# A graph-attention and expert kernel: TensorE's chunk loop written out, ScalarE's loop made twice as long

## What was changed

TensorE's loop over 7 turns becomes straight-line code: 21 chunks with constant buffer numbers and semaphore targets. ScalarE's loop takes 3 turns of six chunks, and three more chunks are written out behind it. The order of the instructions on each engine and every wait stay as they were.

```diff
@@ TensorE @@
                     eng.wait_ge(s_fw, FW)
-                    with eng.Fori(0, TURNS) as i:
+                    for i in range(TURNS):
                         for b in range(DEPTH):
                             chunk(i * DEPTH + b, b)
                     chunk(NC - 1, 0, True)
@@ ScalarE @@
-                    with eng.Fori(0, TURNS) as i:
-                        for b in range(DEPTH):
-                            chunk(i * DEPTH + b, b)
+                    with eng.Fori(0, TURNS // 2) as i:
+                        for b in range(2 * DEPTH):
+                            chunk(i * (2 * DEPTH) + b, b % DEPTH)
+                    for b in range(DEPTH):
+                        chunk((TURNS - 1) * DEPTH + b, b)
                     chunk(NC - 1, 0, True)
```

## What the kernel has to compute

```python
# x [3750,256] f32; 60000 edges sorted by dst; 8 relations, 4 heads of 64; 8 experts, top 2
feat_all = einsum('ni,rhid->rnhd', layernorm(x), conv_weights)
feat_src_e = feat_all[edge_type, src]
feat_dst_e = feat_all[edge_type, dst]
el = sum(feat_src_e * attn_l[edge_type], -1)
er = sum(feat_dst_e * attn_r[edge_type], -1)
e = leaky_relu(el + er, 0.2)
ex = exp(e - segment_max(e, dst)[dst])
alpha = ex / segment_sum(ex, dst)[dst]
x = x + segment_sum(alpha[..., None] * feat_src_e, dst) + h_bias
t = layernorm(x)
p = softmax(t @ router_w.T); rw, re = top_k(p, 2); rw = rw / rw.sum(-1)
combine[n, re] = rw
y = t
for k in range(8):
    y = y + combine[:, k:k+1] * (gelu(t @ w1[k] + b1[k]) @ w2[k] + b2[k])
out = x + y
```

## Where the time went without the edit

| what | value |
|---|---|
| median of 3 runs | 1170.03 us |
| the profiled execution | 1171.73 us, span 1169.9 us |
| busy: PE / DVE / ACT / POOL | 1019.7 / 785.1 / 493.0 / 597.0 us |
| the chain that ended last | PE 63%, "issue" 4% |
| instruction DMA queues q8 and q14 | 59 and 86 packets, 1.67 MB |
| starts of turns 2 to 7: PE idle in the stretches 446.6-449.8, 556.4-560.0, 663.9-667.2, 770.0-773.2, 878.0-881.8, 983.9-987.1 us | 3.2 to 3.8 us each |
| the same place ahead of chunk 22: stretch 1092.4-1094.6 us | 2.2 us |
| granted TensorE clock behind three of them (449.8-453.8, 560.0-565.6, 773.2-780.7 us) | 0.50, 0.70, 0.54 |
| granted TensorE clock at 1094.5-1105.9 us | 1.00 |

### Its profile

How to read it: one execution, slowest core, us unless ns; L and a number is a source line. 1 busy time by engine, 2 the same in 40 slices (tenths; PEclk the granted TensorE clock), 3 DMA queues, 4 the chain that set the end, 5 groups by cost and what they waited for, 6 DMA issues and landing times.

```text
span 1169.9 us, 20772 instructions
## 1 busy us (share of the span) xinstructions
PE 1019.7 (87%) x4654; PEld 749.9 (64%) x4655; DVE 785.1 (67%) x2139; ACT 493.0 (42%) x1472; POOL 597.0 (51%) x610
## 2 busy tenths in 40 slices
PE   7798999997024897999899899979998998999898
PEld 3355455553012685878687687858786886778687
DVE  6947499997057666676766776676767667765552
ACT  5355322222030554355553545443555536354532
POOL 1123000001678777777877677677758776750000
PEclk9999999999557898999999999989999998999999
DMA  8655667675393343344343334333433433380000
GB/s 282 181 175 198 199 219 260 237 265 179 96 259 102 98 117 101 100 112 124 84 119 101 95 94 116 109 93 98 116 90 86 123 96 94 93 99 4 12 10 7
DMA packets 74368, 147.52 MB, mean 126 GB/s; under 512 B 23258, under 2 KB 48000, under 8 KB 70896
## 3 DMA queue, kind: packets, MB, share of 16 engines
q0 software_dynamic: 25664, 71.30, 24.2%
q1 hardware_dynamic: 34127, 42.60, 11.4%
q10 hardware_dynamic: 14432, 31.95, 7.7%
HBM read 105.77 MB, written 40.05 MB: 125 GB/s over the span
## 4 chain that ended last, share of the span: by engine, by line
PE 63%; issue 4%; POOL 2%; DVE 2%; ACT 1%; DMA 0%; ACTq 0%; DVEq 0%; POOLq 0%
PE psh L1033 22%; PE ph L1073 18%; PE py L1087 18%; POOL G_second L957 2%; PE psW L1107 1%; PE psW L1123 1%; DVE G_first L1392 1%; PE psW L1116 1%; PE psS L1053 1%; ACT G_second L1259 1%; PE psW L1102 0%; PE psS L1040 0%; DMA G_second<-node_rows,ir 0%; ACT G_first L1211 0%; PE psS L1056 0%
## 5 line engine op out<-in xcount | busy, mean ns | idle before, releaser
L515 PE MATMUL psf<-wsb,xnT 128*128 128x512 f32 x480 | 233.3, 613 | 1.0 <-DMA wsb<-_L_gnn_conv_weights_dram 1.0
L1073 PE MATMUL ph<-hacc,w1s 128*128 (+1 forms) x960 | 228.2, 383 | 1.7 <-issue 1.7
L1087 PE MATMUL py<-w2s,hT 128*128 128x256 f32 x960 | 224.4, 379 | 0.0
L957 POOL DMA_INDIRECT G_third<-node_rows,ir x168 | 196.3, 1169 | 49.8 <-issue 48.4
L1415 DVE SCALAR_TENSOR_TENSOR xo<-py,comb,xo 128x256 f32 (+1 forms) x240 | 105.3, 479 | 166.3 <-PE py L1087 159.8
L1227 ACT ACTIVATE hT<-ph,b1s 128x256 f32<-128x256 f32 x240 | 100.2, 468 | 233.3 <-PE ph L1073 233.3
L1087 PEld LDWEIGHTS py<-w2s,hT 128*128 128x128 f32 x960 | 182.5, 190 | 24.7
L1073 PEld LDWEIGHTS ph<-hacc,w1s 128*128 128x128 f32 x960 | 176.8, 190 | 30.7 <-issue 9.0
L957 POOL DMA_INDIRECT G_second<-node_rows,ir x168 | 169.3, 1008 | 49.4 <-issue 47.1
L957 POOL DMA_INDIRECT G_first<-node_rows,ir x168 | 168.6, 1004 | 49.1 <-issue 45.4
L1033 PE MATMUL psh<-G_first,OH 128*128 128x260 f32 x384 | 112.8, 447 | 36.3 <-issue 29.2
(11 more groups left out here) (249 smaller groups left out, 1242.7 us busy)
## 6 DMA issues: line engine op xcount, KB each, us to landing
node_rows<-fsb ACTq DMA_DIRECT2D x24, 1040.0 KB, 4.7
dlb<-slot_targets SPq DMA_DIRECT2D x33, 512.0 KB, 4.3
node_rows<-fsb ACTq DMA_DIRECT2D x5, 1024.0 KB, 6.5
residual_rows<-xt SPq DMA_DIRECT2D x5, 768.0 KB, 4.6
xin<-residual_rows SPq DMA_DIRECT2D x15, 256.0 KB, 3.6
out_dram<-xo SPq DMA_DIRECT2D x14, 256.0 KB
xt<-in_x_dram SPq DMA_DIRECT2D x4, 768.0 KB, 6.3
G_first<-node_rows,ir POOLq DMA_INDIRECT x192
```

The lines of the kernel that those rows point to most:

```text
L515: mm = eng.matmul(feature_bank(t, c)[:, :], xnT[:, t % TR, k, :], wsb[:, k, 2 * c:2 * c + 2, :].rearrange("p r d -> p (r d)"), start=(k == ...
L957: eng.indirect_dma_start(G[q // 2][:, q % 2 * HALF + j, :], None, feat_rows, bass.IndirectOffsetOnAxis(ap=ir2[:, q, j:j + 1], axis=0))\
L1073: mm = eng.matmul(ph[e % 2][:, hh * J * P:(hh + 1) * J * P] .rearrange("p (j n) -> p j n", j=J), w1s[:, k, e, hh * P:(hh + 1) * P], hacc[: ...
L1087: mm = eng.matmul(py[e % 2][:, j * D:(j + 1) * D], hT[:, e % 2, hh, j, :], w2s[:, hh, e, :], start=(hh == 0), stop=(hh == KD - 1))
```

## Expected

TensorE's nearly unbroken matmul chain was taken to bound the second stage. Idle time (10 us) and clock gave 21 us together, less 2 us for ScalarE's jumps and other limits: 19 us, 1151 us, between 1143 and 1162.

## On the chip

Run time went down by 0.75%.

The changed kernel takes 1162.48 us (median of 5 runs, 1159.55 to 1163.92) against 1171.91 us (5 runs) of the kernel before: ratio 0.9925, 95% interval 0.9904 to 0.9946. It is faster by 0.75%, about half of the 19 us forecast, and the time lies just above the range. The profiled executions have spans of 1159.0 and 1169.9 us, 10.9 us apart.

A forecast was written before the change was run, and what follows sets the result against it.

The forecast's parts named there:

- TensorE's jump back: At six starts of turns in the second stage: the jump and code reload cost TensorE 1.1 to 1.7 us each.
- the shorter wait would leave the clock alone: Matmuls on G_first: busy 112.8 us against 99.2 at G_second's rate; 13.6 us to go, 3 of them left to chunk 0.
- The idle term: TensorE's "issue" ahead of G_first, 29.2 us against 6.2 ahead of G_second: 10 of the 23 us go.
- this limit: At ScalarE's two remaining jumps, TensorE meets its late slots near slot 20, losing 1 to 2 us each time.
- The prediction's rival: Straight-line code, read once, stalls each of 22 chunks a further 1.5 us: 1184 us; slower was given 0.05.

## Looking back

### Why the prediction was wrong

The kernel became faster by 9.4 us (1171.91 to 1162.48 us, ratio 0.9925), where 19 us and 1151 us were forecast, with a range of 1143 to 1162. The direction and the cause of the gain were right; the size was twice too large, mostly because the clock did not follow the shorter wait.

**The main cause of the gain, as forecast: TensorE's jump back is gone.** The wait ahead of a turn's first chunk was 3.2 to 3.7 us and is 2.1 us at all six starts; what is left is the wait for ScalarE's copy and VectorE's first multiply. The first chunks of turns 2 to 7 take 103.5 us together in place of 118.3, while the chunks between them take 527.6 against 527.5. With TensorE's program alone written out the kernel took 1163.71 us (ratio 0.9918); with ScalarE's loop alone lengthened 1171.88 us (0.9998). The page "Runtime: NRT & Kernel Launch" of the Trainium skill, section "Instruction fetch mechanics", says that a taken branch whose target is not at hand makes the engine wait for its code to be fetched; the trace agrees as far as it goes, with 1.53 to 2.10 us of unexplained wait behind VectorE's multiply at the six jumps and 0.43 to 0.52 us where there is none. The fetch itself was not looked at there.

**The step that failed most: that the shorter wait would leave the clock alone.** The prediction credited 10.6 us to it, on a single place, the start of chunk 22, where a wait of 2.1 us was followed by a granted clock of 1.00. Four of the measured kernels have TensorE's program written out and that same wait at seven places each, the six starts of turns and the start of chunk 22. There the clock fell to the lower level (1.2 of 2.4 GHz, seen as a mean of 0.81 over 8.95 us) behind 15 of 28. In the changed kernel it fell behind four of seven, chunk 22 among them. The busy time of the matmuls on G_first, the buffer of a turn's first chunk, fell by 5.1 us (112.8 to 107.7) in place of 10.6. With 12 matmuls whose result nothing reads put into the gap, the granted clock was 1.00 over the same stretches at 14 of 14 places in two kernels, so it is the idle time there that lets it fall. The page "TensorE: Matmul & The Clock Gate" of the Trainium skill, section "Part 1: The HAM clock gate", says that the gate goes by how busy the array has lately been; the trace agrees with that. What makes one wait of 2.1 us cost the clock and the next one not was not tested.

**The idle term was too large.** 10 us of TensorE's idle time ahead of the matmuls on G_first were forecast to go, 7.8 us went (36.3 to 28.5). The six waits at the starts of turns themselves fell by 7.6 us, from 20.1 to 12.5; the forecast had also counted idle time that stands elsewhere in these chunks. At turn 3 a new wait came: ScalarE still jumps back there, waits 3.4 us ahead of its work where it waits 1.9 us without the jump, and copies finished sums out only behind them; TensorE waits 1.9 us for that copy, and the first chunk gained 0.4 us (18.5 to 18.1). With ScalarE's program written out too it took 16.6 us. The prediction had this limit, 1 to 2 us at each of the two starts where ScalarE still jumps, and took 2 us off in all. The size was about right: without ScalarE's jumps the first chunks of turns 3 and 5 took 1.5 and 0.7 us less (16.6 and 16.5 against 18.1 and 17.2). The thing named was wrong: it expected slots 20 to 23 to be late, and at turn 3 it was the release of a PSUM bank. At turn 5 no wait for ScalarE shows in the changed kernel, where the clock had fallen; with the clock full TensorE waited 0.35 us for ScalarE's exp for the next chunk, which stands behind its eight slots, and the chunk took the same 17.2 us. At turn 2 TensorE waits for VectorE's logits, the attention scores of the next chunk, and these wait for gathered rows (0.8 us, and 2.45 us once the clock was held up).

**A cost that the sum did not have.** The prediction's rival was that straight-line code stalls on code not yet there, at 1.5 us for every chunk. That did not come: the middle chunks are unchanged. But one unexplained wait came at the end: TensorE's first expert matmul behind chunk 22 starts 1.87 us after the last slot in place of 0.36, and this with the clock that fell ahead of chunk 22 makes the last stretch 80.5 us in place of 77.5. In five of the six measured kernels whose TensorE program is written out, a 16 KB packet on the instruction queue q8 moves within 0.5 us of this matmul's start (a packet at 1095.00 to 1095.25 us, the matmul at 1095.33), which would fit a wait for code. But in the kernel before there is one too (packet at 1106.25 to 1106.50, matmul at 1106.28), and the wait is only 0.36 us; and in the kernel that leaves out the branch skipped there the packet comes at least 0.25 us behind the matmul's start, and the wait was 1.43 us. So the cause stays open.

**The account in the profiled pair:** 14.9 us gained in the first chunks of turns 2 to 7, 3.0 lost from chunk 22 on, and 0.9 lost before turn 2, less than what that stretch varies from kernel to kernel (446.2 to 449.7 us): rounded, the 10.9 us between the spans (1169.9 and 1159.0). In the prediction's terms, 21 us less 2 were forecast; 12.9 came on the matmuls on G_first (7.8 idle, 5.1 busy), and 2.8 were lost in waits ahead of expert matmuls (1.7 to 4.5).

**How much the clock was worth.** For the same first chunk, with and without a fall ahead of it, the kernels differ by 0.5 to 1.0 us: at turn 4 it took 16.9 us with a fall and 16.0 to 16.1 without, at turn 6 16.5 to 16.9 and 15.9 to 16.0. Where ScalarE jumps, at turn 5, it took 17.2 us with a fall and 17.0 to 17.2 without. In chunk 22, whose 48 matmul records take 12.87 us after a fall and 11.38 without, it is 1.5 us. Keeping the clock up did not bring the forecast gain. With the gap filled in the changed kernel it took 1161.32 us: turn 4's first chunk took 0.9 us less and the last stretch 2.3 us less (78.2), but at turn 2 TensorE waited 2.45 us for the logits, and at turn 3 the clock fell behind the wait for ScalarE's copy, which made that chunk 3.0 us longer (21.1 against 18.1). With both programs written out and the gap filled the kernel took 1158.23 us (ratio 0.9901), without the filling 1161.66 us (ratio 0.9898). The busy time on G_first fell from 105.9 to 100.8 us, but the first chunks of turns 2 to 7 took 101.2 us in both. So other waits took the place of the slow matmuls, and 0.4 us a start went to the filling itself, which is longer than the gap. A shorter filling was not tried.

### What to carry to other kernels

A loop's jump back costs time only where nothing else is later: TensorE's jumps cost 7.6 us in six turns, ScalarE's, behind them, nothing by themselves. Find the same place without a jump (here the last chunk) and take the difference of the waits. Credit the clock separately, and not from one place: a shorter gap may still be long enough for it to fall, and what it costs is read from gaps of the new length. When the bottleneck engine loses its jump, look at once for the next engine that jumps at the same place, and for what stands behind its longest piece of work: here it was the release of a PSUM bank, not the work itself.

### What the runs showed of the hardware

- A wait of 2.1 us on TensorE lets the clock fall or not: it fell behind 15 of 28 such waits in four kernels, at turn 2 in all four, at turn 3 in none and elsewhere at a different set of places in each. Behind waits of 2.7 to 3.8 us, in the two kernels that keep TensorE's loop, it fell in 12 of 12 cases.
- ScalarE's own jump went with 3.3 to 4.1 us of idle time at starts of turns, against 1.8 to 2.1 us (VectorE's merge) without it. Taking four of its six jumps away was by itself worth nothing (ratio 0.9998), while TensorE still jumped.
- Straight-line code of TensorE cost nothing measurable in the middle of the run (all chunks but the first of each turn 527.6 us against 527.5; 528.8 with ScalarE's written out too). At one place behind it TensorE waited 1.0 to 3.5 us without a reason that the profile shows, against 0.3 to 0.4 us with its loop kept.
